# Last expert stage on lists of chosen tokens, causal mask moved to GpSimd, and extra score units placed in rounds 0, 4 and 9

**Profile.** The page is one execution under the profiler, slowest core; times in us unless marked ns, Lnnn a source line. Parts: engine busy times, 40 slices in busy tenths (PEclk is TensorE's granted clock), DMA queues, the critical chain, the costliest instruction groups (busy, mean ns, idle before and its releaser), DMA issues. The chain is left out here.

```text
span 4620.7 us, 106572 instructions
## 1 busy us (share of the span) xinstructions
PE 4034.0 (87%) x42180; PEld 2366.1 (51%) x42180; DVE 3270.6 (71%) x5044; ACT 2812.0 (61%) x5320; POOL 325.3 (7%) x1217
## 2 busy tenths in 40 slices
PE   3769999999999979999955999999999659978999
PEld 1524444444444458888833333333333236657998
DVE  7468888888888845555555899999999675563222
ACT  3547777777777743333344788888888624433554
POOL 3000000000000000000000000000000001110000
PEclk9879999999999979999977999999999879988999
DMA  5853333323333210000069223232332131120000
GB/s 163 272 140 55 58 55 58 53 53 62 51 54 59 41 56 1 0 0 0 3 184 243 46 53 58 49 58 52 54 59 46 42 122 42 42 77 1 0 0 19
DMA packets 276094, 286.75 MB, mean 62 GB/s; under 512 B 31236, under 2 KB 216280, under 8 KB 274776
## 3 DMA queue, kind: packets, MB, share of 16 engines
q1 hardware_dynamic: 275672, 280.86, 27.0%
HBM read 172.05 MB, written 107.52 MB: 61 GB/s over the span
## 5 line engine op out<-in xcount | busy, mean ns | idle before, releaser
L849 ACT ACTIVATE arenaA<-psum 128x512 f32<-128x512 f32 (+2 forms) x3840 | 2028.1, 582 | 690.4 <-PE psum L755 460.3
L873 DVE TENSOR_REDUCE mp<-psum 128x2 f32<-128x802 f32 x2048 | 1975.9, 991 | 258.4 <-PE psum L704 219.0
L704 PE MATMUL psum<-kst,arenaA 48*128 48x401 bf16 x4096 | 1041.8, 343 | 133.3 <-DVE mp L873 74.9
L793 PE MATMUL psum<-arenaA,arenaB 128*32 128x256 f32 x13312 | 1065.5, 391 | 59.9 <-ACT osb L857 59.8
L755 PE MATMUL psum<-arenaA,kst 51*128 51x256 bf16 (+1 forms) x6656 | 1053.8, 274 | 2.3 <-ACT arenaA L849 2.3
L755 PEld LDWEIGHTS psum<-arenaA,kst 51*128 51x128 bf16 (+1 forms) x6656 | 397.9, 96 | 633.2 <-ACT arenaA L849 562.1
L1238 PEld LDWEIGHTS psum<-arenaA,arenaB 128*128 128x128 f32 x4096 | 535.3, 191 | 45.3 <-ACT arenaB L1297 1.6
L1238 PE MATMUL psum<-arenaA,arenaB 128*128 (+1 forms) x4096 | 539.1, 274 | 0.9 <-ACT arenaB L1297 0.8
L704 PEld LDWEIGHTS psum<-kst,arenaA 48*128 48x128 bf16 x4096 | 322.9, 94 | 315.8 <-DVE mp L873 221.1
L793 PEld LDWEIGHTS psum<-arenaA,arenaB 128*32 128x32 f32 x13312 | 265.7, 108 | 397.3 <-ACT arenaA L849 219.0
L1292 ACT ACTIVATE arenaB<-psum,stat 128x512 f32<-128x512 f32 x256 | 175.9, 687 | 358.8 <-PE psum L1247 358.8
(11 more groups left out here) (166 smaller groups left out, 4145.7 us busy)
## 6 DMA issues: line engine op xcount, KB each, us to landing
kx_d<-arenaB SPq DMA_DIRECT2D x96, 400.2 KB
kst<-kx_d SPq DMA_DIRECT2D x256, 150.1 KB
kst<-kx_d SPq DMA_DIRECT2D x256, 100.1 KB
vx_d<-arenaB SPq DMA_DIRECT2D x32, 768.0 KB
arenaB<-vx_d SPq DMA_DIRECT2D x32, 768.0 KB
arenaB<-in_ctxT SPq DMA_DIRECT2D x32, 400.2 KB, 5.3
kst<-kx_d SPq DMA_DIRECT2D x256, 50.0 KB
qs_d<-arenaB SPq DMA_DIRECT2D x48, 256.0 KB, 3.5
```

Of the source, the lines that this page charges most:

```text
L704: return pe.matmul(psum[:, bank, 0:SC], qst[rows, g, hp, qt * P:(qt + 1) * P], kst[rows, g, hp, k0:k0 + SC], start=True, stop=True)
L793: last = pe.matmul(psum[32 * j:32 * j + VC, 6, 0:T], vq[0:m, g % 2, t, j, :], pr[0:m, je, :], start=(t == 0), stop=(t == KT - 1), skip_gro ...
L849: act.activation(p_ring[0:m, grp % 4, 2 * e:2 * e + 2, 0:n], psum[0:m, t_bank(c, q, u, e), 0:2 * n].rearrange("p (j q) -> p j q", j=2), AC ...
L873: dve.tensor_reduce(mp[:, par, qt, hp:hp + 3:2, quarter], psum[:, bk:bk + 2, 0:SC], AX.X, ALU.max, negate=True).then_inc(s.s_free, 1)
```

**Starting point.**

| what | us |
|---|---|
| median of 3 runs (range) | 4617.96 (4616.42 to 4627.95) |
| the profiled execution's own time / its span | 4622.37 / 4620.7 |
| TensorE, VectorE, ScalarE, GpSimd busy | 4034.0, 3270.6, 2812.0, 325.3 |
| mean granted TensorE clock, share of full speed | 0.949 |
| causal mask matmuls, queries / keys on partitions (2048 each), mean | 0.219 / 0.216 |
| stage e: gates ready, turning them and adding the second bias | 4180 to 4199 |
| stage e: the loop over experts starts / its last matmul | 4199 / 4610 |
| ScalarE Gelu of one 128x512 part in stage e, mean | 0.687 |
| ScalarE copy of one 128x512 chunk in stage e, mean | 0.622 |
| VectorE add into x, 128x512, mean | 0.690 |

**Task.**

```python
# x: (16, 256, 128) = 4096 tokens of 128; ctx: (16, 1601, 64); 16 heads of 8
x = x + causal_attention(ln(x)) + cross_attention(ln(x), ctx)          # stage a
x = x + dense_gated_experts(ln(x))                                     # stage b
x = x + cross_attention(ln(x), ctx)                                    # stage c
y = ln(x)                                                              # x + block(ln(x))
y = y + rope_causal_attention(ln1(y))                                  # stage d
flat = ln2(y).reshape(4096, 128)                                       # stage e
gates = softmax(flat @ Wgate)                # 8 experts
_, top = top_k(gates, 2)
pos = cumsum(mask, axis=0) * mask - 1        # place of a token in its expert's list
keep = (pos < 1024) & mask                   # capacity 1024 per expert
exp_in[e, p] = flat[t]                       # 8 x 1024 rows
exp_out = gelu(exp_in @ W1 + b1) @ W2 + b2   # 128 -> 512 -> 128
moe[t] += exp_out[e, p] * gate[t, e]
x = x + y + moe
```

**Change tried.**

1. Stage e: GpSimd writes each token's row (128 numbers, its row number and its gates) into the lists of its two experts in memory, by 64 indirect DMAs of 128 rows, one after the other, behind the gates and ahead of the experts. The experts then go over 32 tiles of 256 list places (four 256-wide steps each, 128 steps in all). GpSimd writes each tile's results back by token with two more indirect DMAs. At the end both results of each token are loaded (4 MB in four pieces), added to x, and stored. The step that turned the gates and added the second bias to x is gone; a bias table of 512 KB is loaded in its place.
2. The two buffers in memory are filled with constants by two DMAs of 4.3 and 4.2 MB in stage c.
3. In a and d the mask of the keys-on-partitions form is no longer made by matmuls (16 a quad). GpSimd sets the entries to zero after the exponential, with two selects of 128x512 a quad, and PV of these units waits for them.
4. In a and c the rounds that take two S units are 0, 4 and 9 (before: 4, 9, 14 in a and 4, 8, 12 in c).

```diff
             c.og = 2 if c.ns == 1 else 1
             c.place = {}
+            twice_at = (0, 4, 9) if c.cross else ()
+            c.upto = [u + sum(t < u for t in twice_at) for u in range(c.NG + 1)]
             c.plan = attn_plan(c)
...
                     if e:
-                        units = range(u * NS // NG, (u + 1) * NS // NG) if q + 2 < NQ4 else range(0)
+                        units = range(c.upto[u], c.upto[u + 1]) if q + 2 < NQ4 else range(0)
                         beside = (q + 2, units[0]) if len(units) else None
...
                 if own is not None:
                     rows = slice(64 * e, 64 * e + (ROWSM if c.cross else ROWS))
-                    pe.matmul(ps[:, hp, :], kss[rows, g, hp, own * P:(own + 1) * P], qss[rows, g, hp, own * P:T],
-                              start=(hp == 0), stop=False, skip_group_check=True)
-                    for h in range(2):
-                        last = pe.matmul(ps[:, hp, 0:P], sel64[half64, h, :], mask_kq[half64, h, :], start=False,
-                                         stop=bool(c.cross) and hp == 1 and h == 1, skip_group_check=True)
+                    last = pe.matmul(ps[:, hp, :], kss[rows, g, hp, own * P:(own + 1) * P], qss[rows, g, hp, own * P:T],
+                                     start=(hp == 0), stop=bool(c.cross) and hp == 1, skip_group_check=True)
                     if not c.cross:
                         last = pe.matmul(ps[:, hp, :], pick[half64, hp, e, :], mrow[half64, g % 2, own * P:T],
...
             def pv_unit(q, u):
 
                 g = q % QUADS
-                pe.wait_ge(s.p_ready, q * c.NT + 2 * u + 2)
+                own, t, m, n = seg(c, u)
+                if own is None:
+                    pe.wait_ge(s.p_ready, q * c.NT + 2 * u + 2)
+                else:
+                    pe.wait_ge(s.p_masked, 2 * q + own + 1)
                 if u == 0:
...
+            def mask(q, own):
+
+                pool.wait_ge(s.p_ready, q * c.NT + 2 * (KT * c.cross + own) + 2)
+                diagonal = p_ring[:, (q * c.NG + KT * c.cross + own) % 4, :, 0:P]
+                pool.affine_select(out=diagonal, in_=diagonal, compare_op=ALU.is_ge, fill=0.0, base=0,
+                                   pattern=[[0, 4], [1, P]], channel_multiplier=-1).then_inc(s.p_masked, 1)
+
...
             m_parts(0)
             copies(0)
-            for q in range(NQ4 - 1):
-                m_parts(q + 1)
-                if q:
-                    pool.wait_ge(s.pv_done, q * c.NG)
-                copies(q + 1)
+            for q in range(NQ4):
+                if q + 1 < NQ4:
+                    m_parts(q + 1)
+                if c.self_ and not c.cross:
+                    mask(q, 0)
+                if q + 1 < NQ4:
+                    if q:
+                        pool.wait_ge(s.pv_done, q * c.NG)
+                    copies(q + 1)
+                if c.self_:
+                    if c.cross:
+                        mask(q, 0)
+                    mask(q, 1)
...
+                if c.name == "c" and q == 8:
+                    sp.dma_start(xe_d.rearrange("(p n) w -> p n w", p=P),
+                                 fill[:, :].unsqueeze(1).to_broadcast([P, E * CAP // P, RW])).then_inc(filled, 16)
+                if c.name == "c" and q == 16:
+                    sp.dma_start(ye_d.rearrange("(p n) c -> p n c", p=P),
+                                 fill[:, 0:C].unsqueeze(1).to_broadcast([P, 2 * TOK // P, C])).then_inc(filled, 16)
...
+        def moe_gates_dve(dve, c):
...
+            link(dve.tensor_scalar(r_a, r_c, float(CAP), FAR, ALU.is_gt, ALU.mult))
+            link(dve.scalar_tensor_tensor(r_c, rank[:, :, :], -float(CAP), r_c, ALU.mult, ALU.add))
+            link(tt(r_c, r_c, r_a, ALU.add))
+            for one, place, j in ((r_1, r_p1, 0), (r_2, r_p2, 1)):
+                link(tt(r_b, one, r_c, ALU.mult))
+                link(dve.tensor_reduce(place, r_b, AX.X, ALU.add))
+                dve.tensor_scalar(slot_of[:, j, :], place, float(E * CAP - 1), None, ALU.add).then_inc(s.placed, 1)
+            link(tt(r_1, r_1, L, ALU.mult))
+            link(dve.tensor_reduce(r_g1, r_1, AX.X, ALU.add))
+            dve.tensor_copy(xr[:, :, C + 2], r_g1).then_inc(s.placed, 1)
+            link(tt(r_2, r_2, L, ALU.mult))
+            link(dve.tensor_reduce(r_g2, r_2, AX.X, ALU.add))
+            dve.tensor_tensor(xr[:, :, C + 3], r_g2, r_g1, ALU.subtract).then_inc(s.placed, 1)
...
+        def moe_dispatch(pool, c):
+
+            s = c.mo
+            pool.tensor_copy(xr[:, :, C], twice[:, :]).then_inc(made, 1)
+            count["made"] += 1
+            pool.wait_ge(made, count["made"])
+            pool.wait_ge(s.placed, PLACED)
+            pool.wait_ge(filled, 32)
+            for t in range(TILES):
+                for j in range(2):
+                    pool.indirect_dma_start(xe_d, bass.IndirectOffsetOnAxis(slot_of[:, j, t:t + 1], 0), xr[:, t, :], None,
+                                            bounds_check=E * CAP - 1, oob_is_err=False).then_inc(s.sent, 16)
+
+        MT = E * CAP // 256
+
+        def moe_sp(sp, c):
+            s = c.mo
+            sp.wait_ge(s.sent, 16 * 2 * TILES)
+            for t in range(MT):
+                r = t % 4
+                if t >= 4:
+                    sp.wait_ge(s.turned, t - 3)
+                    sp.wait_ge(s.row, t - 3)
+                sp.dma_start(xt[:, r], xe_d[256 * t:256 * (t + 1)].rearrange("(h p) w -> p h w", p=P)).then_inc(s.loaded[r], 16)
+            for r in range(4):
+                sp.wait_ge(s.scattered[r], 32 * (MT // 4))
+            rows = ye_d.rearrange("(t p j) c -> p t j c", p=P, j=2)
+            for i in range(4):
+                sp.dma_start(yl[:, 8 * i:8 * i + 8], rows[:, 8 * i:8 * i + 8]).then_inc(s.yl[i], 16)
+            for i in range(4):
+                sp.wait_ge(s.added, 2 * i + 2)
+                sp.dma_start(out_dram[:, 8 * i:8 * i + 8, :], x3[:, 8 * i:8 * i + 8, :]).then_inc(loaded, 16)
+                count["in"] += 16
+            sp.wait_ge(loaded, count["in"])
+
+        def moe_pe(pe, c):
+            s = c.mo
+
+            def turn(t):
+                r = t % 4
+                pe.wait_ge(s.loaded[r], 16 * (t // 4 + 1))
+                if t >= 2:
+                    pe.wait_ge(s.xa, t - 1)
+                for h in range(2):
+                    last = pe.transpose(psum[:, 6 + t % 2, h * P:(h + 1) * P], xt[:, r, h, 0:C], ident[:, :])
+                last.then_inc(s.turned, 1)
+
+            def up(t, k):
+                q, e, r = FC * t + k, t // 4, t % 2
+                if k == 0:
+                    pe.wait_ge(s.xlo, t + 1)
+                if t % 4 == 0:
+                    pe.wait_ge(s.wlo, FC * e + k + 1)
+                if q >= 2:
+                    pe.wait_ge(s.h, q - 1)
+                to = psum[:, q % 2, 0:256]
+                pe.matmul(to, wh[:, k, e % 2, :], xl[:, r, 0:256], start=True, stop=False)
+                pe.matmul(to, wl[:, k, e % 2, :], xh[:, r, 0:256], start=False, stop=False)
+                pe.matmul(to, wh[:, k, e % 2, :], xh[:, r, 0:256], start=False, stop=True).then_inc(s.g, 1)
+
+            def down(t, k):
+                q, e = FC * t + k, t // 4
+                pe.wait_ge(s.h, q + 1)
+                if k == 0 and t >= 2:
+                    pe.wait_ge(s.sum, t - 1)
+                for h in range(2):
+                    last = pe.matmul(psum[:, 4 + t % 2, h * C:(h + 1) * C], m_h[q % 4][:, h * P:(h + 1) * P], w_out[:, e, k, :],
+                                     start=(k == 0 and h == 0), stop=(k == FC - 1), skip_group_check=True)
+                last.then_inc(s.o, 1)
+
+            turn(0)
+            for t in range(MT):
+                for k in range(FC):
+                    up(t, k)
+                    if k == 1 and t + 1 < MT:
+                        turn(t + 1)
+                    if k:
+                        down(t, k - 1)
+                    elif t:
+                        down(t - 1, FC - 1)
+            down(MT - 1, FC - 1)
...
+        def moe_act(act, c):
+            s = c.mo
+
+            def w_high(e, k):
+                if e >= 2:
+                    act.wait_ge(s.g, FC * 4 * (e - 1))
+                act.activation(wh[:, k, e % 2, :], w_part(e, k), ACT.Copy).then_inc(s.whi, 1)
+
+            def x_high(t):
+                act.wait_ge(s.xa, t + 1)
+                if t >= 2:
+                    act.wait_ge(s.g, FC * (t - 1))
+                act.activation(xh[:, t % 2, 0:256], xa[t % 2], ACT.Copy).then_inc(s.xhi, 1)
+
+            def scale(t):
+                r = t % 4
+                act.wait_ge(s.sum, t + 1)
+                act.wait_ge(s.row, t + 1)
+                if t >= 4:
+                    act.wait_ge(s.scattered[r], 32 * (t // 4))
+                for h in range(2):
+                    act.activation(yo[:, r, h, :], fo[:, t % 2, h, :], ACT.Copy, scale=gain[:, r, h:h + 1]).then_inc(s.y, 1)
+
+            for k in range(FC):
```

(142 more changed lines are left out.)

92 lines of the change are left out of this document (75 added, 17 removed).

**Outcome.** The edit saved 4.8% of the run time.

| | us |
|---|---|
| before, median of 4 runs (range) | 4622.09 (4616.42 to 4627.95) |
| changed, median of 4 runs (range) | 4400.4 (4374.6 to 4429.26) |
| ratio, 95% interval | 0.9521, 0.9493 to 0.9549 |
| the profiled execution of the changed kernel / its span | 4420.33 / 4418.6 |

The change takes 222 us off the median. The four executions lie in two pairs, 4374.6 and 4380.48 with a mean granted TensorE clock of 0.929, and 4420.33 and 4429.26 with 0.913 and 0.911. The profile is of the slower pair; before, all executions lay within 12 us.

What follows compares the result with a forecast made beforehand. The prediction took TensorE to bound the last stage and stage d. Last stage -194, stage d -40, stage a -38, extra units -8 and fills +2 gave -278, so 4340 us, range 4265 to 4435.

Steps and rivals of the forecast that it cites:

- largest term: Last stage: the expert loop falls from 412 to 138 us, 274 saved; with everything set against it the stage nets -194.
- The term for stage d: Stage d: sixteen fewer matmuls save 0.95 us of a quad's 5.0, selects give a third back: -40 us.
- the placement and the fills: Moving the extra score units shifts little where both engines are near 90% busy, -8 us; the fills cost +2.
- The experts at half the step: Last stage: 256-wide steps need 0.44 and 0.40 us; 4.3 us a tile, 32 tiles 138 us, 274 saved.
- The indirect DMAs: Ahead of the experts: 64 at 1.2 us each on GpSimd, 77 us with TensorE idle; each tile's two hide.
- strongest way to a slower kernel: Last stage: an indirect DMA costs GpSimd 5 us, the stage loses some 220, kernel near 4750; slower given 0.04.
- Gates, clock and tail: Last stage: gate turning and bias add save 19 us, gate chain gives back 4; tail costs 15, slow clock 3.
- Stage a: Stage a: TensorE busy 94%, VectorE 87%, so about 0.6 of 0.95 us a quad remains: -38 us.

**Why the prediction was right, and where its terms were off.**

The forecast was 4340 us, with 4265 to 4435 as its range; the changed kernel takes 4400.4. It saves 222 us where 278 were forecast. **The main cause of the measured gain is the last stage on lists of chosen tokens:** with this part alone (and its fills) the kernel took 4456.74 us against 4621.84, and the stretch behind stage d's attention fell from 501.6 to 315.1 us.

The mechanism of this largest term held, and it brought the time into the range. The term for stage d had the wrong sign in the profiled execution, and that the placement and the fills hardly moved the sum is luck. Of the 76 us between the forecast saving of 278 and the 202 between the two profiled spans, stage d makes 69.

- *The experts at half the step.* Forecast: steps of 0.84 us in place of 1.59, 4.3 us a tile with ScalarE's work, 138 us in all. Measured: steps of 0.82, 4.0 us a tile, 128.3 us, where the loop over all tokens took 411.9. The reading of the step by its two kinds of matmul held, and TensorE still bounds the loop: it waited 4.1 us in 115.
- *The indirect DMAs.* Put at 1.2 us each with nothing to price them by, 77 us in all. That this came near is luck: they follow each other every 1.28 us (0.975 busy and a gap of 0.3), 82 us, and with the barrier and the first load 89.8 us pass. The two of each tile are hidden. The forecast's strongest way to a slower kernel needed 5 us for each.
- *Gates, clock and tail.* The stretch up to the experts was to become 15 us shorter and became 8 us shorter (80.0 to 72.0), with TensorE at half clock in both. The slow clock behind the idle stretch was put at 3 us: TensorE started on the experts at 4262.5 with the granted clock 0.50, which was 0.68 from 4266 to 4270 and 1.00 from then on, about 6 us at half, so some 3 us lost by this estimate. The tail was to become 15 us longer and became 18 us longer. The stage as a whole: -194 forecast, -184 in the profiled execution and -186.5 alone.
- *Stage a: near, for another reason.* The forecast gave the mask matmuls 38 us: they brought 34.1 (with the extra score units back in their old rounds stage a's attention took 1336.6 us against 1370.7 before the change). It reasoned that the matmuls are worth 0.95 us a quad, 61 us, and that VectorE, busy 87%, keeps a part of it back. It kept back nothing: TensorE's waits in this stage were 70.1 us with the mask matmuls and 69.0 without them. The matmuls were worth 0.53 us a quad, and all of it was gained.
- *Placement and fills.* The forecast took both for small, -8 and +2. Neither is. The new rounds take 13.5 us off stage a and 21.5 us off stage c (1124.9 with the fills moved away, against 1146.4), where TensorE hardly waits for ScalarE's output copy any more (in stage a 42.7 us with the old rounds, 1.4 with the new), though it then waits more for the maxima. The fills put 22.4 us on stage c (1168.8 with the fills and the old rounds). In stage c the two mis-sized terms cancel. The fills were taken as next to free. Behind them on the same queue the 3 KB loads of the maxima needed 13.60 us to be issued in place of 1.47, and TensorE, which needs these rows for its next score, waited 11.8 us behind the first fill and 3.7 behind the second. That is 15.5 of the 22 us; where the rest goes was not traced. Moving the fills to stage b took away both their place in the queue and their traffic, so the two are not told apart as causes.
- *Stage d, the step that failed.* The forecast: TensorE bounds the stage, 16 matmuls fewer are 0.95 us of each quad's 5.0, and GpSimd's selects take a third of that back, so -40 us. Measured: -18 us in an execution with full clock, and +29 in the profiled execution of the changed kernel. Two parts of it failed. First, the price of a matmul: at full clock TensorE's busy time fell by 0.53 us a quad, not 0.95, and 0.24 of that turned into waits for VectorE's maxima and the rows made of them (all waits for maxima 14.8 us in 100, before 9.5). The selects take back next to nothing: put beside the old matmuls they cost 1.3 us in 329, and without them the changed stage still did 642 matmuls in 50 us. Second, and larger, the forecast took the full clock for given. TensorE was busy 85% where it had been busy 90%, the granted clock fell to half in the middle of the stage, and it stayed there for 142 of 358 us in the profiled execution. With the matmuls put back in stage d alone the clock stayed full in the stage, the executions lay within 4 us, and the median was 4385.58, 15 us better than with them gone.

How far the clock's part is shown: the profiled executions without these matmuls agree with it. Stage d took 310.9 us at a mean clock of 0.933 with the extra score units in their old rounds, 315.5 at 0.929 without any mask there, 358.4 at 0.913 in the changed kernel, and 373.0 at 0.910 with the fills moved. The changed kernel's two executions at 0.929 are 40 to 55 us faster than those at 0.911 and 0.913; that stage d made this difference is inferred, since only one of them was profiled. In each kernel that keeps stage d's matmuls the executions lie within 12 us of each other, in the four that do not within 55, 44, 17 and 64 us. The 17 belong to the kernel with the old rounds, whose stage d is the changed one and whose four mean clocks stayed at 0.928 or more. So fewer matmuls go with a clock that can fall, not with one that must, and why it falls in some executions early and in others late or not at all is open.

Sum for the changed kernel with stage d's matmuls left as they were: last stage -186, mask in a -34, rounds -13 in a and -21 in c, fills +22, stage b and the rest -3, together -235, or 4386; measured 4385.58. Against this, stage d's change brings between -11 and +44 us, by the executions of the changed kernel; its two faster executions gain 5 and 11, the other two lose 35 and 44.

**What to carry to other kernels.**

Where an engine is 90% busy with waits for others in between, the mean time of its matmuls is not what leaving them out gives: here 0.53 us of busy time a quad in place of 0.95, and 0.29 us a quad of the stage's time. So count the waits that stay, and put the chain beside the busy time. Matmuls taken off TensorE went with a lost full clock here, in a stage that was 85% busy without them, so look at the granted clock by stretches and at the spread of the executions, and keep the matmuls where they cost little. A large transfer that nothing waits for can still hold up small ones issued behind it: here moving two fills to a stage with idle queues took 22.8 us off the stage that they had stood in.

**What the runs showed of the hardware.**

The clock does not come back by load alone. At half clock TensorE was busy 49.75 of 50 us in the changed kernel's stage d, more than the 45 that kept the full clock before, and the clock stayed at half until the attention had ended, 142 us. At the start of the same stage it had been at half too, with TensorE busy 9.9 of 10 us, and there it rose to full after 32 us. The Trainium skill, "TensorE: Matmul & The Clock Gate", Part 1, says that "the default state is throttled, and activity releases the throttle". By that rule the clock should have risen again in the 142 us; the start of the stage agrees with it, the later stretch does not. What it is that the chip counts as activity in such a stretch, no run here shows.

GpSimd needed 0.975 us for each indirect DMA of 128 rows of 528 bytes, 1.28 from one to the next. The destinations lie in a buffer of 4.3 MB, and the barrier was passed 5.3 us after the last of the 64 had ended (4254.3 to 4259.64).

A 4.3 MB write from SBUF, repeated from one row in each partition, landed 25 us after its issue, and issuing two small loads behind it on the same queue took 13.60 us instead of 1.47.
